# Weights that arrive already transposed, in a cross-attention and routed feed-forward kernel

## The chip, the cores and the metric

The kernel runs on one core of a Trainium2 chip. The core has a matrix engine (PE, also called TensorE; its weight loads are listed as PEld), a vector engine (DVE), a scalar engine (ACT), a general engine (POOL, which here also issues the indirect DMAs), and SP, which issues the other DMAs. Each engine works through its own list of instructions in order and waits on semaphores that other engines raise. PE writes only to eight PSUM banks; DVE and ACT carry results from there into SBUF. The metric is device time of one execution in microseconds, the median of several runs; inputs are laid out on the host before that time starts.

## The reference

There are 4 batches of 512 tokens of width 128. Each token is normalised, attends to 77 context rows (keys and values are the same array, one head, with a mask), the result is normalised and added. Then a feed-forward block follows: a shared expert for all tokens, and 8 routed experts of which each token takes the two with the highest score.

```python
x = x + xattn(layernorm(x), ctx, ctx, mask, gamma, beta)
h = layernorm(x)
out = silu(h @ Wg_s.T) * (h @ Wu_s.T) @ Wd_s.T          # shared expert, inner width 256
scores, idx = top_k(sigmoid(h @ Wr.T + rb), 2)
cw = (one_hot(idx, 8) * scores[..., None]).sum(-2)
for e in range(8):
    out = out + cw[..., e:e+1] * (silu(h @ Wg[e].T) * (h @ Wu[e].T) @ Wd[e].T)
x = x + out
```

All data is float32. Wg and Wu are 256 x 128 per expert, Wd is 128 x 256, and every product contracts over the second axis of its weight.

## The kernel before, in words

Attention runs batch by batch (b = 0 to 3). PE transposes the tokens (`turn("x", b)`), multiplies them with the context (`logits`), DVE and ACT make the softmax, PE transposes the probabilities (`turn("p", b)`) and multiplies them with the values (`values(b, half)`), and DVE normalises into the rows h (`norm`, `h_rows`, L719). POOL computes the small roots between these stages (L390, L410, L416: a power of a 128 x 4 tile) and, for batches 0 and 1, the low part of h (`remainder`, L421).

Then come the two halves of the routing. PE transposes h (`turn("h", b)`, L1043) and multiplies it with the router's weights (`router`, L1097); ACT takes the exponent; DVE finds the two best experts of each token (`best`, `picks`; the running count of tokens per expert is the scan on L760); two small products on PE (`places`, L1109 and L1111) turn the counts into places; DVE writes the places into `slot` (`slots`, L771 and L774). The first half (batches 0 and 1) is done long before the second.

POOL then scatters the rows of h into a table in DRAM that is sorted by expert, with one indirect DMA per 128 rows and per choice: 32 in all (`scatter`, L436), 16 of them for the first half. SP loads blocks of 128 table rows (`xt`), and 39 steps follow, each with one block and the weights of one expert: PE transposes the block (L1237), multiplies it with gate and up weights (L1123 to L1125), transposes the product (L1251) and multiplies it with the down weights (L1259); POOL sends the result rows back with another indirect DMA (`send`, L491). SP's loads for steps 0 to 7 wait for the first 16 scatters, those for steps 8 to 15 for the next 8, the others for the last 8. A step takes up one of 8 buffers, which is free again when the send of the step eight before has landed.

Beside the routing PE works through the shared expert (`shared_up`, `shared_down`), with DVE's products on L789 and ACT's gates on L610.

The float32 products with gate and up weights are made of three fast products: each operand is split into a rounded part (`_hi`) and the rest (`_lo`). So each expert's gate and up weights exist as `w_hi` and `w_lo`.

In this kernel the weights arrive as they lie in the reference, with rows of 128 or 256 numbers. PE transposes each 128 x 128 piece against the identity (`turn_weights`, through `turn_pieces` on L1015) into a PSUM bank, ACT copies the bank into `w_hi` or `w_down` (`take_weights`, L540, L542, L543, L545), and for the gate and up weights DVE subtracts `w_hi` from the same bank into `w_lo` (`split_weights`, L782). There are 14 such turns of 2 to 4 pieces each; the router's weight is one further piece of 8 x 128. Five of them go through the two banks that the transposes of x, p and h use in turn (the list `THROUGH` gives that order; each turn waits until the bank's user of two turns before has been copied out), the other nine through two banks that are idle by then. The order on each engine is written out by hand.

## Time and profile before

| | |
|---|---|
| median of 3 runs | 148.65 us (148.63 to 149.15) |
| the profiled execution | 147.85 us, of which the span of its instructions is 146.1 us |
| busy in the span: PE, PEld | 119.5 us (82%), 100.6 us (69%) |
| DVE, ACT, POOL | 106.3 us (73%), 74.6 us (51%), 96.0 us (66%) |
| the chain that ended last | PE 40%, POOL 21%, issue 15%, DMA 11%, ACT 4% |
| indirect DMAs on POOL | 32 scatters of 974 ns, 39 sends of 972 ns |

A busy share is an average over the whole span. Which engine sets the pace differs by stage: the table above alone doesn't tell whether time taken off PE is seen at the end. For that the timelines of POOL and of PE are read beside each other, at the place where one hands over to the other. In the timelines the first number is the start in us from the span's start, the second the time from the first instruction's start to the last one's end; the bracket at the end is the time that the engine stood idle before it and who released it. PE's ends are modelled, so the distance between two starts is the better measure of one instruction's price there. The granted clock of PE is given as a share of 2.4 GHz, and has the two levels 1.00 and 0.50.

### The profile page before, as it was taken

The page shows a single profiled execution, that of the slowest core. Times are in us where ns is not written, and L with a number is a line of the kernel's source. Part 1 is how long each engine was busy: PE and PEld are TensorE (multiplying, and loading weights), DVE is VectorE, ACT ScalarE, POOL GpSimd, SP SyncE. Part 2 cuts the span into 40 slices and gives each one's busy share as a digit, 9 for nine tenths or more (in the row PEclk, how much of TensorE's full clock was granted, in tenths as well). Part 3 has the DMA queues.
Part 4 walks back from the last instruction along what each step waited for, and adds up shares of the span by engine and source line. Part 5 has one row for each costly group of instructions (what it writes and reads, how often), then busy time and mean ns, then how long its engine had stood idle before and what let it go on. Part 6 is the DMA issues. An engine that isn't in the chain of part 4 may idle for free.

```text
span 146.1 us, 3358 instructions
## 1 busy us (share of the span) xinstructions
PE 119.5 (82%) x735; PEld 100.6 (69%) x736; DVE 106.3 (73%) x434; ACT 74.6 (51%) x231; POOL 96.0 (66%) x134
## 2 busy tenths in 40 slices
PE   6839997899699999959999959899899999982000
PEld 6729886698578979946876747788788878871000
DVE  5955969978969997946898446577767767766373
ACT  3405897967458853514764435466556556642000
POOL 7473569996697777777777777776655665768000
PEclk9965899995999999999999999999999999999555
DMA  4699990220036411163354514433223311112994
GB/s 133 157 296 303 313 294 16 63 83 0 19 109 195 143 56 52 45 162 98 99 144 133 147 44 142 112 96 103 73 73 91 91 54 43 54 38 60 323 380 171
DMA packets 21655, 18.28 MB, mean 125 GB/s; under 512 B 2576, under 2 KB 18457, under 8 KB 21641
## 3 DMA queue, kind: packets, MB, share of 16 engines
q1 hardware_dynamic: 19369, 13.40, 32.4%
q0 software_dynamic: 2272, 4.72, 9.9%
q8 instruction: 5, 0.08, 0.2%
q14 instruction: 9, 0.07, 0.2%
HBM read 10.22 MB, written 6.85 MB: 117 GB/s over the span
## 4 chain that ended last, share of the span: by engine, by line
PE 40%; POOL 21%; issue 15%; DMA 11%; ACT 4%; DVE 3%; SPq 3%; POOLq 0%; DVEq 0%
POOL table L436 15%; PE bank_X L1259 7%; PE bank_O L1123 5%; POOL results L491 5%; DMA xs<-in_x 4%; PE bank_O L1124 4%; PE bank_O L1125 4%; PE bank_O L1082 4%; DMA results<-hT,side 4%; PE bank_O L1251 3%; DMA wu_raw<-results 3%; PE bank_X L1015 2%; PE bank_L L1072 2%; PE bank_L L1097 2%; PE bank_L L1237 2%
## 5 line engine op out<-in xcount | busy, mean ns | idle before, releaser
L491 POOL DMA_INDIRECT results<-hT,side x39 | 37.9, 972 | 18.3 <-issue 15.5
L436 POOL DMA_INDIRECT table<-rows,slot x32 | 31.2, 974 | 11.3 <-issue 9.0
L1259 PE MATMUL bank_X<-w_down,xs 128*128 x156 | 24.2, 278 | 0.1
L647 ACT ACTIVATE sgT<-bank_O 128x256 f32<-128x256 f32 x39 | 15.0, 384 | 18.3 <-PE bank_O L1125 18.3
L963 DVE COPY xs<-bank_O 128x256 f32<-128x256 f32 x39 | 16.5, 422 | 6.0 <-PE bank_O L1251 3.8
L1123 PE MATMUL bank_O<-w_hi,hTt_hi 128*128 x39 | 18.9, 485 | 2.3 <-DVE hTt_lo L950 2.1
L1259 PEld LDWEIGHTS bank_X<-w_down,xs 128*128 128x128 f32 x156 | 20.4, 191 | 0.5 <-issue 0.3
L651 ACT ACTIVATE hT<-bank_X,side 128x128 f32<-128x128 f32 x39 | 14.3, 368 | 12.0 <-PE bank_X L1259 11.7
L947 DVE COPY side<-xt 128x4 f32<-128x4 f32 x39 | 7.1, 182 | 14.8 <-ACT hTt_hi L641 9.2
L957 DVE TENSOR_TENSOR xs<-sgT,bank_O 128x256 f32<-128x256 f32 x39 | 16.0, 410 | 0.7 <-ACT sgT L647 0.7
L1251 PE MATMUL bank_O<-ident,xs 128*128 128x128 f32 x78 | 15.1, 276 | 0.6 <-ACT hT L651 0.4
L1124 PE MATMUL bank_O<-w_lo,hTt_hi 128*128 x39 | 15.5, 397 | 0.0
L1125 PE MATMUL bank_O<-w_hi,hTt_lo 128*128 x39 | 15.4, 395 | 0.0
L1251 PEld LDWEIGHTS bank_O<-ident,xs 128*128 128x128 f32 x78 | 10.4, 140 | 7.3 <-DVE xs L957 2.8
L1237 PE MATMUL bank_L<-ident,xt 128*128 128x128 f32 x39 | 10.9, 279 | 2.6 <-DMA xt<-table 1.6
L641 ACT CAST hTt_hi<-bank_L 128x128 fp32r<-128x128 f32 x39 | 10.1, 260 | 4.3 <-PE bank_L L1237 4.3
L950 DVE TENSOR_TENSOR hTt_lo<-bank_L,hTt_hi 128x128 fp32r<-128x128 f32 x39 | 11.1, 285 | 0.0
L1123 PEld LDWEIGHTS bank_O<-w_hi,hTt_hi 128*128 128x128 f32 x39 | 7.3, 188 | 4.1 <-issue 3.7
L1082 PE MATMUL bank_O<-c_both,pT 77*128 77x256 f32 x32 | 8.1, 390 | 0.7 <-ACT pT L531 0.7
L1125 PEld LDWEIGHTS bank_O<-w_hi,hTt_lo 128*128 128x128 f32 x39 | 7.3, 187 | 1.8
L1237 PEld LDWEIGHTS bank_L<-ident,xt 128*128 128x128 f32 x39 | 5.6, 143 | 3.6 <-DMA xt<-table 1.9
L1123 PE MATMUL bank_O<-hT_hi,w_hi 128*128 128x512 f32 x16 | 7.8, 484 | 0.3 <-DVE xs L789 0.2
(168 smaller groups left out, 264.1 us busy)
## 6 DMA issues: line engine op xcount, KB each, us to landing
xt<-table SPq DMA_DIRECT2D x39, 66.0 KB
xs<-in_x SPq DMA_DIRECT2D x4, 256.0 KB, 5.2
wg_raw<-in_L_ffn_Wg SPq DMA_DIRECT2D x4, 256.0 KB, 5.2
wu_raw<-in_L_ffn_Wu SPq DMA_DIRECT2D x4, 256.0 KB, 5.5
wd_raw<-in_L_ffn_Wd SPq DMA_DIRECT2D x4, 256.0 KB, 5.5
rows<-rows SPq DMA_DIRECT2D x4, 256.0 KB, 2.7
wg_raw<-results SPq DMA_DIRECT2D x4, 256.0 KB, 3.9
wu_raw<-results SPq DMA_DIRECT2D x4, 256.0 KB, 4.3
```

Source lines behind the costliest of these rows:

```text
L436: pool.indirect_dma_start(out=table, out_offset=bass.IndirectOffsetOnAxis(ap=slot[:, h, k, j:j + 1], axis=0), in_=rows[:, 2 * h + j // J, ...
L491: pool.indirect_dma_start(out=results, out_offset=bass.IndirectOffsetOnAxis(ap=side[u][:, DEST - D:DEST - D + 1].bitcast(I32), axis=0), in ...
L647: act.activation(sg[u % 2], bG[u % 2][:, 0:I], ACT.Silu).then_inc(esg_d, 1)
L651: act.activation(yt[u], bY[u % 2][:, 0:D], ACT.Copy, scale=side[u][:, SCORE - D:SCORE - D + 1]).then_inc(ey_sb, 1)
L957: dve.tensor_tensor(act_a[u % 2], sg[u % 2], bG[u % 2][:, I:2 * I], ALU.mult).then_inc(ea_d, 1)
L963: dve.tensor_copy(aT[u % 2], bS[u % 2][:, 0:I]).then_inc(eaT_d, 1)
L1123: pe.matmul(to, l_hi, r_hi, start=True, stop=False)
L1124: pe.matmul(to, l_hi, r_lo, start=False, stop=False)
L1125: return pe.matmul(to, l_lo, r_hi, start=False, stop=True)
L1237: pe.transpose(bH[u % 2][:, 0:P], xt[u][:, 0:D], ident[:]).then_inc(xh_ps, 1)
L1251: ins = pe.transpose(bS[u % 2][:, c * P:(c + 1) * P], act_a[u % 2][:, c * P:(c + 1) * P], ident[:])
L1259: ins = pe.matmul(bY[u % 2][:, 0:D], aT[u % 2][:, c * P:(c + 1) * P], w_down[:, bass.ds(e * I + c * D, D)], start=(c == 0), stop=(c == IC ...
```

## The change

The host lays all weights out as the products read them, with the contracted axis first. Gate and up weights of all experts become one array of 128 x 4608, the down weights one of 128 x 2304, the router's weight one of 128 x 8. They are loaded straight into `w_up`, `w_down` and `wrT`. All of `turn_weights` is gone: 14 turns on PE with 55 transposes, and ACT's copies of the down and router weights. For each of the 9 gate and up weights ACT still rounds into `w_hi` and DVE still subtracts into `w_lo`, but both now read `w_up` in SBUF where they read a PSUM bank before. ACT's first such cast stands behind the fourth softmax's exponents where it stood ahead of them; the others keep their places in the order of ACT, those of DVE all do. The list `THROUGH` has no weights in it any more, so the transposes of p, h alternate between the two banks among themselves. SP issues 8 DMAs for the weights, of up to 512 KB each, in place of 15; the two results buffers at the end lie in `w_up`.

```diff
-        THROUGH = [("x", 0), ("c", 0), ("x", 1), ("x", 2), ("p", 0), ("x", 3), ("p", 1), ("p", 2),
-                   ("w", 0), ("w", 1), ("p", 3), ("h", 0), ("w", 2), ("h", 1), ("w", 3), ("w", 4), ("h", 2), ("h", 3)]
-        WEIGHTS = [("down", E), ("up", E), ("down", 0), ("down", 2), ("up", 0), ("up", 1), ("up", 2), ("down", 4),
-                   ("up", 3), ("up", 4), ("up", 5), ("up", 6), ("up", 7), ("down", 6)]
+        THROUGH = [("x", 0), ("c", 0), ("x", 1), ("x", 2), ("p", 0), ("x", 3), ("p", 1), ("p", 2),
+                   ("p", 3), ("h", 0), ("h", 1), ("h", 2), ("h", 3)]
+        WEIGHTS = [E] + list(range(E))
...
-            sp.dma_start(wr_raw[:], wr).then_inc(router_in, 16)
+            sp.dma_start(wrT[:], wrT_in).then_inc(router_in, 16)
...
+            sp.dma_start(w_up[:, E * 2 * I:], w_up_in[:, E * 2 * I:]).then_inc(up_in[0], 16)
+            sp.dma_start(w_down[:, E * I:], w_down_in[:, E * I:]).then_inc(down_in, 16)
             for n in range(E // 2):
-                e = 2 * n
-                sp.dma_start(wg_raw[:, e:e + 2], wg[e:e + 2].rearrange("e (c p) d -> p e c d", p=P)).then_inc(we_in[n], 16)
-                sp.dma_start(wu_raw[:, e:e + 2], wu[e:e + 2].rearrange("e (c p) d -> p e c d", p=P)).then_inc(we_in[n], 16)
-                sp.dma_start(wd_raw[:, e:e + 2], wd[e:e + 2].rearrange("e p i -> p e i")).then_inc(we_in[n], 16)
+                cols = slice(n * 4 * I, (n + 1) * 4 * I)
+                sp.dma_start(w_up[:, cols], w_up_in[:, cols]).then_inc(up_in[n + 1], 16)
+            for n in range(2):
+                cols = slice(n * E // 2 * I, (n + 1) * E // 2 * I)
+                sp.dma_start(w_down[:, cols], w_down_in[:, cols]).then_inc(down_in, 16)
...
             def take_weights(at):
-                kind, n = WEIGHTS[at]
-                act.wait_ge(w_turned, at + 1)
-                if kind == "up":
-                    ins = act.copy(w_hi[:, n * 2 * I:(n + 1) * 2 * I], bW(at)[:])
...
+                cols = slice(WEIGHTS[at] * 2 * I, (WEIGHTS[at] + 1) * 2 * I)
+                act.wait_ge(up_in[(at + 1) // 2], 16)
+                act.copy(w_hi[:, cols], w_up[:, cols]).then_inc(w_taken, 1)
...
             def split_weights(at):
...
-                    dve.tensor_tensor(w_lo[:, cols], bW(at)[:], w_hi[:, cols].bitcast(F32), ALU.subtract).then_inc(w_split, 1)
+                dve.tensor_tensor(w_lo[:, cols], w_up[:, cols], w_hi[:, cols].bitcast(F32), ALU.subtract).then_inc(w_split, 1)
...
-            def turn_weights(at):
-                kind, n = WEIGHTS[at]
-                pe.wait_ge(ws_in if n == E else we_in[n // 2], 48)
...
-                turn_pieces(bW(at), pieces).then_inc(w_turned, 1)
...
+    laid["w_up"] = np.stack([w_g, w_u]).transpose(3, 1, 0, 2).reshape(D, (E + 1) * 2 * I)
+    laid["w_down"] = w_d.reshape(E + 1, D, IC, P).transpose(3, 0, 2, 1).reshape(P, (E + 1) * I)
+    laid["w_router"] = np.asarray(inputs["L0_ffn_Wr"]).T
```

On PE, around the transposes of the third and fourth batch's probabilities (`masks` holds them) and the third batch's product with the values, the rows before are these (bank_X are the two banks of the transposes; in brackets the semaphores that an instruction waits for):

```order
L1040 MATMUL bank_X<-ident,masks 77x128 [waits pr_d,taken]
L1040 MATMUL bank_X<-ident,masks 77x128 [waits pr_d] x3
L1015 MATMUL bank_X<-ident,wd_raw 128x128 [waits router_in,taken,ws_in]
L1015 MATMUL bank_X<-ident,wd_raw 128x128
L1015 MATMUL bank_X<-ident,wr_raw 128x8
L1015 MATMUL bank_X<-ident,wg_raw 128x128 [waits taken,ws_in]
L1015 MATMUL bank_X<-ident,wg_raw 128x128
L1015 MATMUL bank_X<-ident,wu_raw 128x128 x2
L1082 MATMUL bank_O<-c_both,pT 128x256 [waits x1_d,c_ready,taken]
L1082 MATMUL bank_O<-c_both,pT 128x256 x3
L1040 MATMUL bank_X<-ident,masks 77x128 [waits pr_d,w_split,w_taken]
L1040 MATMUL bank_X<-ident,masks 77x128 [waits pr_d] x3
```

Now the same stretch reads:

```order
L1000 MATMUL bank_X<-ident,masks 77x128 [waits pr_d,taken]
L1000 MATMUL bank_X<-ident,masks 77x128 [waits pr_d] x3
L1021 MATMUL bank_O<-c_both,pT 128x256 [waits x1_d,c_ready,taken]
L1021 MATMUL bank_O<-c_both,pT 128x256 x3
L1000 MATMUL bank_X<-ident,masks 77x128 [waits pr_d,taken]
L1000 MATMUL bank_X<-ident,masks 77x128 [waits pr_d] x3
L1021 MATMUL bank_O<-c_both,pT 128x256 [waits x1_d,c_ready,taken]
L1021 MATMUL bank_O<-c_both,pT 128x256
```

The seven weight pieces between the two turns are gone, and the waits for `w_split` and `w_taken` with them: the fourth batch's turn waits only for a bank that ACT has copied.

On PE, from the last part of `values(3, 1)` behind the router's products to the end of the shared expert's first two products (the two products that give the places, L1109 and L1111, come next, and read DVE's `picked` and `gone`), before:

```order
L1082 MATMUL bank_O<-c_both,pT 128x256 x2
L1015 MATMUL bank_X<-ident,wd_raw 128x128 [waits w_split,w_taken,we_in1]
L1015 MATMUL bank_X<-ident,wd_raw 128x128 x3
L1015 MATMUL bank_X<-ident,wg_raw 128x128 [waits taken,we_in0]
L1015 MATMUL bank_X<-ident,wg_raw 128x128
L1015 MATMUL bank_X<-ident,wu_raw 128x128 x2
L1123 MATMUL bank_O<-hT_hi,w_hi 128x512 [waits h_lo_d,w_split,x1_d]
L1124 MATMUL bank_O<-hT_lo,w_hi 128x512
L1125 MATMUL bank_O<-hT_hi,w_lo 128x512
L1123 MATMUL bank_O<-hT_hi,w_hi 128x512
L1124 MATMUL bank_O<-hT_lo,w_hi 128x512
L1125 MATMUL bank_O<-hT_hi,w_lo 128x512
```

Now (L1062 to L1064 are the shared expert's products, L1048 is the first of `places`):

```order
L1021 MATMUL bank_O<-c_both,pT 128x256 x2
L1062 MATMUL bank_O<-hT_hi,w_hi 128x512 [waits h_lo_d,w_split,x1_d]
L1063 MATMUL bank_O<-hT_lo,w_hi 128x512
L1064 MATMUL bank_O<-hT_hi,w_lo 128x512
L1062 MATMUL bank_O<-hT_hi,w_hi 128x512
L1063 MATMUL bank_O<-hT_lo,w_hi 128x512
L1064 MATMUL bank_O<-hT_hi,w_lo 128x512
```

Eight weight pieces between `values(3, 1)` and the shared expert's first product are gone; that product follows directly, with the same waits.

On PE, at the turns of h of the first two batches, which the router's products (L1095, then L1097) follow, before:

```order
L1043 MATMUL bank_X<-ident,rows 128x128 [waits h_d,w_split,w_taken]
L1043 MATMUL bank_X<-ident,rows 128x128 [waits h_d] x3
L1015 MATMUL bank_X<-ident,wd_raw 128x128 [waits taken,we_in0]
L1015 MATMUL bank_X<-ident,wd_raw 128x128 x3
L1043 MATMUL bank_X<-ident,rows 128x128 [waits h_d,taken]
L1043 MATMUL bank_X<-ident,rows 128x128 [waits h_d] x3
L1095 MATMUL bank_L<-rb_b,ones 128x64 [waits sc_d,w_taken,taken]
```

Now:

```order
L1003 MATMUL bank_X<-ident,rows 128x128 [waits h_d,taken]
L1003 MATMUL bank_X<-ident,rows 128x128 [waits h_d] x3
L1003 MATMUL bank_X<-ident,rows 128x128 [waits h_d,taken]
L1003 MATMUL bank_X<-ident,rows 128x128 [waits h_d] x3
L1034 MATMUL bank_L<-rb_b,ones 128x64 [waits sc_d,router_in,taken]
```

The four pieces of a down weight between the two turns are gone. By the list `THROUGH` both turns of h went through the same bank before, since the weight's turn between them took the other; now they use one bank each, so the second turn's wait on `taken` is for an earlier copy of ACT's than the first turn's.

## Rows read from the trace of the kernel before

**Rows 1.** The page, busy time, share of the span and instructions of each engine.
```profile
PE 119.5 (82%) x735; PEld 100.6 (69%) x736; DVE 106.3 (73%) x434; ACT 74.6 (51%) x231; POOL 96.0 (66%) x134
```

**Rows 2.** Timeline of POOL from the first scatter on: start, length, line, operation, idle.
```profile
37.34 1.24 POOL L436 DMA_INDIRECT table<-rows,slot  x1 [1.95 <-DVE slot L774]
...
42.71 1.12 POOL L436 DMA_INDIRECT table<-rows,slot  x1 [0.20 <-issue]
...
58.05 0.96 POOL L436 DMA_INDIRECT table<-rows,slot  x1 [0.30 <-issue]
...
74.47 0.96 POOL L491 DMA_INDIRECT results<-hT,side  x1 [0.30 <-issue]
...
93.43 0.96 POOL L491 DMA_INDIRECT results<-hT,side  x1 [0.30 <-issue]
```

**Rows 3.** Timeline of PE at the first step, and at the product of step 11.
```profile
63.72 0.33 PE L1237 MATMUL bank_L<-ident,xt 128*128 128x128 f32 x1 [1.30 <-DMA xt<-table]
...
85.70 0.49 PE L1123 MATMUL bank_O<-w_hi,hTt_hi 128*128 x1 [1.48 <-DVE hTt_lo L950]
```

**Rows 4.** Timeline of PE ahead of the first slots.
```profile
27.33 0.60 PE L1015 MATMUL bank_X<-ident,wd_raw 128*128 128x128 f32 x4
28.25 0.66 PE L1043 MATMUL bank_X<-ident,rows 128*128 128x128 f32 x4 [0.32 <-ACT hT L533]
...
29.20 1.95 PE L1097 MATMUL bank_L<-wrT,hT 128*128 128x8 f32 x16
31.00 1.11 PE L1082 MATMUL bank_O<-c_both,pT 77*128 77x256 f32 x4
31.95 0.60 PE L1015 MATMUL bank_X<-ident,wd_raw 128*128 128x128 f32 x4
...
32.85 0.78 PE L1123 MATMUL bank_O<-hT_hi,w_hi 128*128 128x512 f32 x1
...
35.89 0.51 PE L1111 MATMUL bank_L<-gone,ones 128*128 128x64 f32 x2
```

**Rows 5.** Timeline of POOL ahead of its first scatter.
```profile
26.20 1.01 POOL L416 TENSOR_TENSOR r<-v,minus_half 128x4 f32<-128x4 f32 x1
...
34.12 1.27 POOL L421 TENSOR_TENSOR hT_lo<-hT,hT_hi 128x512 fp32r<-128x512 f32 x1
```

**Rows 6.** Timeline of DVE: first half's routing, and the second half's scan.
```profile
27.24 1.12 DVE L719 TENSOR_SCALAR rows<-base,mv,r 128x128 f32<-128x128 f32 x4 [0.21 <-POOL r L416]
...
31.44 0.20 DVE L730 TENSOR_SCALAR key<-ex 128x64 f32<-128x64 f32 x1 [0.76 <-ACT ex L567]
...
34.14 1.41 DVE L760 TENSOR_TENSOR_SCAN gone<-going,picked 128x72 f32<-128x72 f32 x1
...
36.43 0.29 DVE L771 TENSOR_TENSOR atk<-pick,bank_L 128x128 f32<-128x128 f32 x1 [0.52 <-PE bank_L L1111]
...
50.13 0.31 DVE L760 TENSOR_TENSOR_SCAN gone<-going,picked 128x72 f32<-128x72 f32 x1
```

**Rows 7.** Busy time by microsecond: PE, PEld, DVE, ACT, POOL; then PE's clock, DMA.
```profile
8.00:9.00 1.00, 0.00 (x0) 0.00 (x0) 0.97 (x4) 0.00 (x0) 0.84 (x1) 0.87 0.98 261
...
31.00:32.00 1.00, 1.00 (x7) 0.85 (x7) 0.52 (x6) 0.22 (x1) 0.83 (x3) 1.00 0.00 0
...
34.00:35.00 1.00, 1.00 (x4) 0.81 (x3) 0.97 (x2) 1.00 (x1) 1.00 (x2) 0.50 0.00 0
...
36.00:37.00 1.00, 0.83 (x7) 0.59 (x6) 0.53 (x3) 0.13 (x1) 0.00 (x0) 0.97 0.00 0
```

**Rows 8.** Chain of waits: products at either clock; start, length to the next.
```profile
11.04 3.33 PE bank_L L1072 x16
...
33.62 0.43 PE bank_O L1124
...
45.42 0.79 PE bank_L L1097 x8
...
86.19 0.24 PE bank_O L1124
```

**Rows 9.** Timeline of DVE and of POOL: two subtractions beside scatters.
```profile
46.11 1.28 DVE L725 TENSOR_TENSOR hT_lo<-hT,hT_hi 128x512 fp32r<-128x512 f32 x2
...
46.66 0.96 POOL L436 DMA_INDIRECT table<-rows,slot  x1 [0.30 <-issue]
47.92 0.96 POOL L436 DMA_INDIRECT table<-rows,slot  x1 [0.30 <-issue]
```

More of the change, by code:

```diff
@@ L56, with bass_xattn_moe @@
 SOONER = 3
-def bass_xattn_moe(nc, x, ctx_in, mask, gamma, beta, wg_s, wu_s, wd_s, wg, wu, wd, wr, rb, out):
+def bass_xattn_moe(nc, x, ctx_in, mask, gamma, beta, w_up_in, w_down_in, wrT_in, rb, out):
     table = nc.dram_tensor("table", [TABLE, ROW], F32).ap()
@@ L240, in bass_xattn_moe @@
         mask_in = [sem(f"mask_in{b}") for b in range(B)]
-        we_in = [sem(f"we_in{n}") for n in range(E // 2)]
-        c_in, affine_in, router_in, ws_in = sem("c_in"), sem("affine_in"), sem("router_in"), sem("ws_in")
+        up_in = [sem(f"up_in{n}") for n in range(1 + E // 2)]
+        c_in, affine_in, router_in, down_in = sem("c_in"), sem("affine_in"), sem("router_in"), sem("down_in")
         zeroed, const_ready, iotas, const_f = sem("zeroed"), sem("const_ready"), sem("iotas"), sem("const_f")
@@ L583, in _ @@
             take("p", 2)
+            exponent(3)
             take_weights(0)
-            exponent(3)
-            take_weights(1)
             take("p", 3)
@@ L626, in _ @@
             take_y(0)
-            take_weights(9)
+            take_weights(4)
             shared_gate(5)
-            take_weights(10)
-            take_weights(11)
+            take_weights(5)
+            take_weights(6)
             shared_gate(6)
             take_y(1)
-            take_weights(12)
+            take_weights(7)
             shared_gate(7)
-            take_weights(13)
+            take_weights(8)
             def turn_tokens(s, u, r):
@@ L928, in _ @@
             scores(1)
[L929 removed]
+            split_weights(6)
             plan_rows(0)
[L931 removed]
+            split_weights(7)
             shared_product(6)
@@ L1017, in turn_pieces @@
                 return ins
[L1019 to L1025 removed]
             def turn(kind, n):
                 at = nth(kind, n)
[L1029 removed]
+                if at >= 2:
+                    pe.wait_ge(taken, at - 1)
                 if kind == "x":
@@ L1044, in turn @@
                     ins.then_inc(turned, 1)
[L1046 to L1065 removed]
             def logits(b):
[L1068 removed]
+                pe.wait_ge(taken, max(nth("x", b), nth("c", 0)) + 1)
                 if b >= 2:
@@ L1330 @@
     arrays, args = {}, []
-    for name in _INS:
-        a = np.ascontiguousarray(inputs[name])
+    laid = {name: inputs[name] for name in _INS}
+    routed = [np.asarray(inputs[f"L0_ffn_W{k}"]) for k in "gud"]
+    shared = [np.asarray(inputs[f"L0_ffn_W{k}_s"])[None] for k in "gud"]
+    w_g, w_u, w_d = (np.concatenate([r, s]) for r, s in zip(routed, shared))
+    laid["w_up"] = np.stack([w_g, w_u]).transpose(3, 1, 0, 2).reshape(D, (E + 1) * 2 * I)
+    laid["w_down"] = w_d.reshape(E + 1, D, IC, P).transpose(3, 0, 2, 1).reshape(P, (E + 1) * I)
+    laid["w_router"] = np.asarray(inputs["L0_ffn_Wr"]).T
+    laid["router_bias"] = inputs["L0_ffn_rb"]
+    for name, values in laid.items():
+        a = np.ascontiguousarray(values)
         arrays[f"in_{name}"] = a
```

117 lines of the change are left out of this document (25 added, 92 removed).

## The prediction

> **What bounds the kernel now.** The busy shares come first, and they mislead: PE is busy for 82% of the span and POOL for 66% [rows 1], so taking work off PE looks like time won. The timeline of POOL, read next, says otherwise. From the first scatter at 37.34 us POOL does nothing but indirect DMAs, and apart from one pause behind the third of them for a root of the fourth batch, it does so without a gap: the one at 42.71 and the one at 93.43 are 40 instructions apart, 50.72 / 40 = 1.268 us each, and the idle time between two is always about 0.30 "issue", which waits for nobody [rows 2]. Thirty-two scatters and the first sends stand in this row, whatever PE does. The timeline of PE is read beside it. Before the first step PE stands idle for 1.30 us until a block of the table has landed, and before the product of step 11 for 1.48 us until DVE has its operand [rows 3], which DVE could write only when the send of step 3 had freed its buffer. So from 37 to about 93 us POOL leads and PE follows; the steps after that are PE's, but they start when POOL lets them. The whole rest of the run hangs on one moment: when DVE writes the first half's slots, and POOL's first scatter can start.
>
> What leads to that moment is read backwards. The slot's first operation (36.43) waits for PE's second product of places, at 35.89 [rows 6, 4]. That one needs two things that come almost together. PE itself has just come from the shared expert's first six products, which start at 32.85, behind eight transposes of weights [rows 4]. And DVE's scan must be done, which runs from 34.14 to 35.55 [rows 6]. The scan stands in a chain from the router: its products start at 29.20 and take 1.95 [rows 4], DVE goes on at 31.44 when ACT's exponent is there, and reaches the scan 2.70 later [rows 6].
>
> **The change part by part.** Transposes behind the first slots. Of the 14 turns nine stand there; each costs about what the four at 31.95 cost until the next work of PE, (32.85 - 31.95) / 2 = 0.45 [rows 4], so 9 x 0.45 = 4.1 us of PE. All of it lies under POOL's row: PE waits longer ahead of the first step, 1.30 + 4.1 = 5.4 us at least. At the end this is worth nothing.
>
> That idle time has a price of its own. In the microsecond from 8 to 9 PE did nothing, and its granted clock fell from 1.00 to 0.50 (from 2.4 GHz to 1.2): the mean is 0.87 [rows 7]. It will be at the lower level when the steps begin. A product costs 0.43 there against 0.24 [rows 8]. If five microseconds of work go by before it rises, some 2.2 us are lost, and PE's wait at step 11 (1.48) takes up the most of it. The bounds are 0 and 2.2 - 1.48 = 0.7; I take 0, since other, smaller waits lie before step 11, and keep 0.7 for the range.
>
> Transposes ahead of the first slots. The seven pieces behind the third batch's probabilities and the four between the two turns of h leave PE earlier, but the second turn of h needs DVE's rows, written from 27.24 to 28.36, and those start when POOL's root (26.20 to 27.21) is done [rows 5, 6], which the change doesn't touch. The turn itself starts at 28.25 after 0.32 of waiting for ACT [rows 4]; now it waits for the last of these rows instead, and ends about 0.25 earlier. That is all that comes through of eleven pieces. With the router's work as before, the scan would start at 33.89.
>
> The eight transposes at 31.95 are 0.90 us directly ahead of the shared expert's first product [rows 4]. PE is ready for the places' second product 0.25 + 0.90 = 1.15 earlier, but the scan isn't. It takes 1.41 us in the first half and 0.31 in the second, for the same shape [rows 6]; beside the long one POOL runs its subtraction into hT_lo, 34.12 to 35.39 [rows 5], and the scan ends 0.16 after it. The scan is held for as long as that subtraction lasts. POOL's time for it is unmoved. If the scan comes behind it again, it ends at 35.5, the second product starts at 35.55 to 35.60 in place of 35.89, and with PE at full clock takes 0.1 less: slots 0.3 to 0.45 earlier.
>
> The clock speaks against even that. PE ran at 1.00 in the microsecond from 31 and at 0.50 in that from 34; the shared expert's first products were done at the low level, and it rose again behind them, in that from 36 [rows 7]. Before it fell, PE had been at transposes and at the router's products of eight columns. In the changed kernel there is less on PE in this stretch, so I expect it to fall earlier, somewhere in the router. The trace has no router product at the low level; the nearest is L1072 with 3.33 / 16 = 0.21 a product, against 1.95 / 16 = 0.12 for the router's at the high one [rows 8, 4]. If half of the router's 16 run low, the chain is 8 x 0.09 = 0.7 later, the scan and the two comparisons ahead of it meet POOL's subtraction anyhow, values(3, 1), 0.95 now (31.95 - 31.00 [rows 4]), costs 0.95 x 0.19 / 0.24 = 0.75 more, and of the 1.15 that PE had won nothing is left: slots 0.3 to 0.45 later. I take the middle of these two, a shift of 0.
>
> ACT and DVE. ACT loses six copies and casts from SBUF; it is busy for 51% [rows 1]. DVE's nine subtractions keep their places. Neither sets POOL's row. Their sum is 0; how a subtraction with two SBUF operands gets on with POOL is a rival below. Loads: fewer and larger pieces in the order of before, behind the inputs; no wait for a weight stands in the chain before, and what comes last now, the routed experts' down weights, is read in the steps only. 0.
>
> The sum is made against the profiled execution: 147.85 + 0 = 147.85. The median of the runs is 148.65, 0.80 above it, and the clock's fall in a place that differs from run to run may be a part of that. I put the shift on the median: 148.6 us.
>
> At one place a page speaks against the change. The Trainium skill, "SBUF — State Buffer", section "SBUF: two separate sides", says that DVE and GpSimd (POOL) share a pair of SBUF ports under an exclusive lock, that a DVE operation with two SBUF inputs asks for it against a GpSimd one that reads SBUF, and that the loser stands still for the whole instruction. The scan beside POOL's subtraction agrees with it (1.41 against 0.31). Two subtractions with two SBUF inputs ran beside scatters, 1.28 for both, while the scatters kept 0.96 and their distance of 1.26 [rows 9]: here the trace shows no lock. By the rule the sum would grow as the third rival says; by the rows it doesn't.
>
> **The rivals.** First, the scan overtakes. At full clock through the router it would start at 33.89, 0.23 ahead of POOL's subtraction, and take 0.31: done at 34.2. Then PE decides: 1.15 earlier with its six products at the low clock; at the high one (6 x 0.19 = 1.1 more) DVE is late again, and the second product starts at 34.25, 1.65 earlier. Time: 148.65 - 1.15 or 1.65 = 147.5 or 147.0. For it speaks the margin, against it that it needs the clock up where PE has less to do than before. Chance 0.2.
>
> Second, and on the other side: the clock falls ahead of the router and stays down. Then all 16 products cost 0.09 more, 1.45 us, values(3, 1) 0.8 more and the six products after it stay at 0.43. PE is later by 1.45 + 0.8 - 1.15 = 1.1 at the places. It decides as soon as PE gets there behind 35.9. Time: 149.75. For it: PE idles between its turns from 21 to 28 more than before. Against it: the third and fourth batch's products with the values stay in that stretch. Chance 0.15.
>
> Third (the page's rule above would make it so), DVE's subtractions and POOL's scatters shut each other out. Eight of the nine stand beside scatters, at 0.64 to 0.68 each (half of 1.28 [rows 9] is the lower): 8 x 0.66 = 5.3 us on POOL's row, 153.9 us. Against it: the same two rows. Chance 0.05.
>
> Fourth, PE leads where I say that POOL does: then the 4.1 us count, 144.5 us. Against it: 40 scatters and sends at an even distance. Chance 0.05.
>
> The forecast, a shift within 0.45 either way, keeps 0.55.
>
> **How the numbers follow.** About 0.5%, 0.74 us, is what a measurement of this kernel can tell from no change. The forecast lies within it; a tail of 0.02 of it on the fast side goes beyond. Faster: 0.2 + 0.05 + 0.02 = 0.27. Slower: 0.15 + 0.05 = 0.20. The same: 0.53. The range reaches from the middle of the first rival, 147.2, to the second with the bound of 0.7 for the clock at the first step half added, 149.75 + 0.35 = 150.1; it leaves out the third, the fourth and the fast half of the first, 0.2 together. The forecast's own range is 148.1 to 149.1.
>
> **What would show it.** The first scatter in the changed profile: its start against 37.34 is the whole change of the time, within 0.3. POOL's distances of 1.26 up to the nineties show the bound; a scatter of over 1.1 beside a subtraction of DVE's speaks for the third rival. The scan's length (0.31 or over 1) tells the first rival from the forecast; the granted clock while the router runs tells the second. PE's idle time ahead of the first step must be over 5 us, and the wait at step 11 shorter than 1.48. If the first scatter starts at the same time and the end comes much earlier, the reading of POOL's row is wrong.

## The result: the changed kernel is slower

The changed kernel takes 152.38 us in the median of 4 runs (151.11 to 154.47), the kernel before 148.64 on the same chip: a ratio of 1.022, 95% interval 1.013 to 1.030. The prediction was 148.6 us with a range up to 150.1; both were exceeded. On the chips used later, executions of one kernel lie far apart (the kernel before from 144.89 to 161.52 us on one of them); ratios leave disturbed executions out (where too few are left there is none), medians don't, and the experiments below are therefore read by stages of the trace. The profiled execution took 153.01 us with a span of 151.2, against 147.85 and 146.1. The page of the changed kernel, busy time and PE's clock:

```profile
PE 122.8 (81%) x680; PEld 102.7 (68%) x681; DVE 105.9 (70%) x434; ACT 72.2 (48%) x225; POOL 97.4 (64%) x134
...
PEclk9999999955869965999699999999999999999555
```

PE has 55 instructions fewer than in [rows 1] and is busy for 3.3 us longer: it works at its low clock more often (mean granted clock 0.894, before 0.927). POOL's timeline shows where the end went; it answers to [rows 2]:

```profile
38.51 1.24 POOL L416 DMA_INDIRECT table<-rows,slot  x1 [0.90 <-DVE slot L743]
...
50.37 1.46 POOL L416 DMA_INDIRECT table<-rows,slot  x1 [0.30 <-issue]
...
54.66 1.46 POOL L416 DMA_INDIRECT table<-rows,slot  x1 [0.30 <-issue]
...
60.22 1.35 POOL L416 DMA_INDIRECT table<-rows,slot  x1 [0.31 <-issue]
63.55 0.96 POOL L416 DMA_INDIRECT table<-rows,slot  x1 [1.97 <-issue]
...
79.58 0.96 POOL L471 DMA_INDIRECT results<-hT,side  x1 [1.17 <-ACT hT L620]
```

The even row of before is broken. The first scatter is 1.17 us later (38.51 against 37.34). Three scatters take 1.46, 1.46 and 1.35 in place of 0.96: 1.39 us. Ahead of the second half's first scatter (63.55) POOL stands for 1.97 in place of 0.30: 1.67. Ahead of the first send it waits 1.17 in place of 0.30: 0.87. Together 5.10 us, the difference of the spans (151.2 - 146.1). The first scatter's 1.17 is in two parts. DVE writes the second batch's rows of h, which the turn transposes, from 27.80 where [rows 6] has 27.24, so 0.56 of it was there before the routing began:

```profile
27.80 1.12 DVE L688 TENSOR_SCALAR rows<-base,mv,r 128x128 f32<-128x128 f32 x4 [0.20 <-POOL r L396]
```

This start differs from execution to execution (26.75 in e1 and 24.25 in e9 below, the second of them the same kernel as this), so the 0.56 isn't shown to come from the change. From these rows to the first scatter it is 10.10 us before and 10.71 now: 0.61 of the loss lies there.

The late first scatter and the gap ahead of 63.55 have different causes. PE ahead of the first scatter answers to [rows 4], its clock (after the engines' busy time) to [rows 7]:

```profile
28.29 1.01 PE L1003 MATMUL bank_X<-ident,rows 128*128 128x128 f32 x4 [0.31 <-DVE rows L688]
...
29.59 2.84 PE L1036 MATMUL bank_L<-wrT,hT 128*128 128x8 f32 x16
```

```profile
30.00:31.00 1.00, 1.00 (x8) 1.00 (x8) 1.00 (x7) 0.57 (x1) 1.00 (x2) 0.72 0.84 233
31.00:32.00 1.00, 1.00 (x6) 1.00 (x6) 0.23 (x4) 0.00 (x0) 0.92 (x1) 0.50 0.15 35
```

The second turn of h starts where it did (28.29, before 28.25), but the granted clock falls to 0.50 (1.2 GHz) inside the router's 16 products: they take 2.84 us where they took 1.95. In the kernel before it fell after 32. The turn itself is no fixed mark: in the changed kernel it starts 0.49 behind the start of DVE's rows and then stands on them one after another, before it started 1.01 behind them, held by a copy of ACT's.

The rest comes from ACT and DVE. ACT's timeline, then DVE's:

```profile
47.64 1.28 ACT L541 ACT_TABLE_LOAD   x1
48.94 0.22 ACT L541 ACTIVATE ex<-bank_L 128x64 f32<-128x64 f32 x1
49.06 0.61 ACT L520 CAST w_hi<-w_up 128x512 fp32r<-128x512 f32 x1
...
58.91 0.60 ACT L581 ACTIVATE sgT<-bank_O 128x512 f32<-128x512 f32 x1 [5.26 <-PE bank_O L1064]
59.40 1.13 ACT L520 CAST w_hi<-w_up 128x512 fp32r<-128x512 f32 x2
```

```profile
49.70 0.69 DVE L749 TENSOR_TENSOR w_lo<-w_up,w_hi 128x512 fp32r<-128x512 f32 x1 [2.94 <-ACT w_hi L520]
50.31 1.28 DVE L694 TENSOR_TENSOR hT_lo<-hT,hT_hi 128x512 fp32r<-128x512 f32 x2
51.52 0.31 DVE L699 TENSOR_SCALAR key<-ex 128x64 f32<-128x64 f32 x1
...
54.61 0.68 DVE L749 TENSOR_TENSOR w_lo<-w_up,w_hi 128x512 fp32r<-128x512 f32 x1
...
60.05 0.69 DVE L749 TENSOR_TENSOR w_lo<-w_up,w_hi 128x512 fp32r<-128x512 f32 x1 [2.14 <-ACT w_hi L520]
...
62.59 0.18 DVE L712 TENSOR_SCALAR rows<-score 128x16 f32<-128x16 f32 x1
```

DVE stands for 2.94 us for a cast that ACT makes only behind the second half's exponent and its table load. The weights had long landed. In the old order this cast stood directly behind the one before it. A second wait, 2.14 us at 60.05, is of the same kind: the cast of expert 4 at 59.40 stands behind a gate that waits for PE until 58.91, and in the old order it stood ahead of that gate. Everything of the second half on DVE, up to the scores at 62.59 that POOL's scatter waits for, is late with the two.

### The profile page after: what moved, and what is told of

Same layout as the page of the kernel before. It is cut to its first block, busy times and chain, and to the rows that moved or that the text cites. A ratio compares the mean times of both kernels' runs of the same rounds, so it can differ in the third digit from the quotient of the medians.

```text
span 151.2 us, 3221 instructions
## 1 busy us (share of the span) xinstructions
PE 122.8 (81%) x680; PEld 102.7 (68%) x681; DVE 105.9 (70%) x434; ACT 72.2 (48%) x225; POOL 97.4 (64%) x134
## 3 DMA queue, kind: packets, MB, share of 16 engines
HBM read 10.22 MB, written 6.85 MB: 113 GB/s over the span
## 4 chain that ended last, share of the span: by engine, by line
PE 53%; DVE 10%; issue 10%; DMA 9%; POOL 7%; ACT 5%; SPq 4%; DVEq 0%; POOLq 0%
PE bank_O L1062 8%; PE bank_X L1185 8%; PE bank_O L1063 7%; PE bank_O L1064 7%; PE bank_O L1177 4%; DMA xs<-in_x 4%; PE bank_X L1093 3%; POOL results L471 3%; DMA w_up<-results 3%; PE bank_O L1021 3%; PE bank_L L1036 2%; PE bank_L L1163 2%; PE bank_L L1011 2%; PE bank_X L1003 2%; DMA results<-hT,side 1%
## 5 line engine op out<-in xcount | busy, mean ns | idle before, releaser
L416 POOL DMA_INDIRECT table<-rows,slot x32 | 32.6, 1018 | 11.9 <-issue 10.4
L1062 PE MATMUL bank_O<-w_hi,hTt_hi 128*128 x39 | 19.2, 491 | 0.6 <-DVE hTt_lo L917 0.4
L1064 PE MATMUL bank_O<-w_hi,hTt_lo 128*128 x39 | 15.5, 397 | 0.0
L581 ACT ACTIVATE sgT<-bank_O 128x512 f32<-128x512 f32 x8 | 4.8, 599 | 13.0 <-PE bank_O L1064 13.0
L1021 PE MATMUL bank_O<-c_both,pT 77*128 77x256 f32 x32 | 9.4, 436 | 1.5 <-ACT pT L511 1.5
L749 DVE TENSOR_TENSOR w_lo<-w_up,w_hi 128x512 fp32r<-128x512 f32 x9 | 6.1, 681 | 6.3 <-ACT w_hi L520 6.3
L1062 PE MATMUL bank_O<-hT_hi,w_hi 128*128 128x512 f32 x16 | 9.4, 585 | 1.3 <-DVE base L675 0.9
L1093 PE MATMUL bank_X<-w_down,xs 128*128 128x128 f32 x64 | 9.3, 307 | 0.0
```

The source lines that it names most:

```text
L416: pool.indirect_dma_start(out=table, out_offset=bass.IndirectOffsetOnAxis(ap=slot[:, h, k, j:j + 1], axis=0), in_=rows[:, 2 * h + j // J, ...
L1021: ins = pe.matmul(bO[2 * (b % 2) + half][:, (j % 2) * 2 * D:(j % 2 + 1) * 2 * D], pT[:, b, j * P:(j + 1) * P], c_both[:, b].rearrange("t n ...
L1062: pe.matmul(to, l_hi, r_hi, start=True, stop=False)
L1064: return pe.matmul(to, l_lo, r_hi, start=False, stop=True)
```

## The experiments

Two theories were put up first. Theory 1: the cost is an order on ACT. The description of the change says that the other casts keep their places. They don't: the list of weights had entries for down weights among those for up weights, and when these went, the calls `take_weights(n)` were numbered anew and a wrong one was dropped. Behind the first gate, where the casts of experts 1 and 2 stood, one call is left, and the call at the end, which had been a down weight's, was kept. From expert 2 on, every up-cast stands one place later on ACT, and DVE's subtractions kept theirs. (The cast that the description does move, the shared expert's, stands behind the fourth softmax's exponents in both kernels; what stood ahead of them was the copy of a down weight.) Theory 2: the cost is PE's clock, which falls for want of the transposes. A third came from the three long scatters: each begins just behind the start of a DVE operation that reads both operands from SBUF (50.31, 54.61, 60.05). The first of these is the subtraction of h, which read SBUF before as well and has only moved.

Three stretches of the traces tell them apart: from the start of PE's second turn of h to the first scatter, from there to the 32nd scatter, and from there to the end. The starts, in us, and the time of the router's 16 products:

| kernel | turn of h | 1st scatter | 32nd | span | to 1st | 1st to 32nd | router |
|---|---|---|---|---|---|---|---|
| before | 28.25 | 37.34 | 83.31 | 146.1 | 9.09 | 45.97 | 1.95 |
| changed | 28.29 | 38.51 | 88.46 | 151.2 | 10.22 | 49.95 | 2.84 |
| e1 | 27.24 | 37.46 | 83.51 | 146.5 | 10.22 | 46.05 | 2.78 |
| e2 | 27.59 | 38.76 | 86.97 | 150.6 | 11.17 | 48.21 | 2.56 |
| e3 | 32.56 | 41.12 | 87.16 | 151.3 | 8.56 | 46.04 | 1.95 |
| e4 | 26.67 | 36.92 | 82.99 | 146.7 | 10.25 | 46.07 | 3.22 |
| e5 | 27.56 | 36.33 | 84.59 | 148.6 | 8.77 | 48.26 | 1.95 |
| e6 | 27.78 | 36.76 | 82.87 | 146.1 | 8.98 | 46.11 | 1.95 |
| e7 | 32.12 | 41.54 | 88.17 | 151.2 | 9.42 | 46.63 | 2.20 |
| e8 | 28.21 | 37.18 | 84.35 | 147.5 | 8.97 | 47.17 | 1.95 |
| e9 | 24.74 | 36.19 | 84.12 | 147.1 | 11.45 | 47.93 | 3.58 |
| e10 | 27.79 | 38.05 | 84.32 | 148.3 | 10.26 | 46.27 | 3.22 |
| e11 | 36.58 | 47.39 | 93.88 | 156.8 | 10.81 | 46.49 | 3.58 |
| e12 | 27.81 | 36.29 | 82.30 | 146.3 | 8.48 | 46.01 | 1.95 |

From the 32nd scatter to the end each has 62.7 to 64.1 us, the kernel before 62.8 and the changed one 62.7: nothing of the loss is there. Since the turn's own start moves, the first stretch is better compared from the start of DVE's rows: 10.10 before, 10.71 in the changed kernel and in e1, 10.74 in e4, 10.76 in e10, 11.94 in e9, and 9.87, 9.85 and 9.36 in e6, e8 and e12.

**e1, the order undone.** On ACT:

```diff
             shared_gate(0)
             take_weights(2)
+            take_weights(3)
...
             router_exponent(1)
-            take_weights(3)
+            take_weights(4)
...
             take_y(0)
-            take_weights(4)
-            shared_gate(5)
             take_weights(5)
+            shared_gate(5)
             take_weights(6)
+            take_weights(7)
...
             take_y(1)
-            take_weights(7)
-            shared_gate(7)
             take_weights(8)
+            shared_gate(7)
```

> The changed kernel with one edit: ACT's casts of the routed gate and up weights go back to the places they had before (expert 2 directly behind expert 1's, and so on; the last cast ahead of the last gate). Theory 1 (the hand-written order: in the change each cast from expert 2 on slid one place back, so DVE's third expert subtraction stands 2.9 us for ACT, and the second half's routing is late): that wait goes, POOL's wait of 1.97 us ahead of the second half's scatters and its wait of 1.17 ahead of the first send go, together 2.5 us: 150.0 us against about 152.4, with the first scatter still near 38.5. Theory 2 (PE's clock, lost with the transposes): DVE's wait goes but PE still idles and its products stay at 0.43 us in the fifties, so most of POOL's waits stay: 151.5 us or more. Theory 3 (SBUF ports): scatters of 1.35 to 1.46 us stay where a subtraction of DVE's began just ahead of them, two to four of them, about 0.5 us each.

Median 149.3 us (148.0 to 150.09), the kernel before beside it 148.74; ratio 1.019 (1.012 to 1.027). DVE and POOL in its trace:

```profile
45.64 0.68 DVE L749 TENSOR_TENSOR w_lo<-w_up,w_hi 128x512 fp32r<-128x512 f32 x1
...
48.17 0.20 DVE L699 TENSOR_SCALAR key<-ex 128x64 f32<-128x64 f32 x1 [0.65 <-ACT ex L541]
...
57.32 0.18 DVE L712 TENSOR_SCALAR rows<-score 128x16 f32<-128x16 f32 x1
```

```profile
37.46 1.24 POOL L416 DMA_INDIRECT table<-rows,slot  x1 [0.97 <-DVE slot L743]
...
54.37 1.03 POOL L416 DMA_INDIRECT table<-rows,slot  x1 [0.30 <-issue]
...
59.50 0.96 POOL L416 DMA_INDIRECT table<-rows,slot  x1 [0.30 <-issue]
```

The 2.94 us are gone, the scores are there 2.00 us ahead of the second half's first scatter (57.50 against 59.50), and the row of scatters takes 46.05, before 45.97. Of the long scatters one of 1.03 is left, where two to four were expected. PE runs at the low clock between them here too (the changed kernel's clock over the span 0.894, this one's 0.892), and it doesn't matter to the row. What is left is the first stretch: 10.22. How much it costs isn't settled: 0.4 us by the spans of the profiles, 0.56 by the medians, 1.9% by the ratio.

**e2, transposes put back** into a free bank, 55 of them at the old places, results unused:

```diff
             turn("p", 2)
+            pe.wait_ge(const_ready, 4)
+            spare(7)
...
             turn("h", 0)
+            spare(4)
...
             values(3, 1)
+            spare(8)
```

> The changed kernel with 55 transposes of a constant put back on PE at the places where the weights' transposes stood; nobody reads them. Theory 1: DVE's wait for the cast of expert 2 stays (2.9 us), and with it most of POOL's waits: 151 us or more. Theory 2: PE keeps the high clock where it did before, the first scatter comes back to about 37.3 and the products in the fifties cost 0.24: 149.3 us. Theory 3 alone would change nothing: 152.4.

Median 152.4 (149.97 to 155.83), ratio 1.009 (1.004 to 1.014). The second stretch is 48.21, with POOL's gap still there:

```profile
62.52 0.96 POOL L416 DMA_INDIRECT table<-rows,slot  x1 [1.88 <-issue]
```

So the transposes don't bring the row back, against theory 2. Nor do they bring the first scatter back to 37.3: it starts at 38.76, the router is partly at the low clock (2.56), and the first stretch takes 11.17. The time alone would not have told: the ratio is smaller than in e1, the median larger.

**e3, both.**

> Both edits: ACT's casts at their old places and the 55 idle transposes on PE. Theories 1 and 2 together leave only what theory 3 costs (about 1.4 us of longer scatters): 150.0 us with theory 3, 148.6 without it. If neither theory is right it stays near 152.

Median 152.09 of 4 (147.94 to 153.05), no ratio. The row is whole (46.04). In the profiled execution the clock stood at 0.50 from 12 to 28 us, so all came about 4 us later, and it had risen when the router came: the first stretch, with PE at full clock up to the scatter, takes 8.56. As a test of the sum of the two the time is inconclusive.

**e4, the order undone and DVE subtracting from PSUM.** ACT copies the weights of experts 1 to 7 into a bank first:

```diff
+                    act.copy(bW(at)[:], w_up[:, cols]).then_inc(w_bank, 1)
                 act.copy(w_hi[:, cols], w_up[:, cols]).then_inc(w_taken, 1)
...
-                dve.tensor_tensor(w_lo[:, cols], w_up[:, cols], w_hi[:, cols].bitcast(F32), ALU.subtract).then_inc(w_split, 1)
...
+                whole = bW(at)[:] if at >= 2 else w_up[:, cols]
+                dve.tensor_tensor(w_lo[:, cols], whole, w_hi[:, cols].bitcast(F32), ALU.subtract).then_inc(w_split, 1)
```

> ACT's casts at their old places, and for the weights from expert 1 on ACT also copies them into a PSUM bank that is idle (7 copies of 0.59 us more on ACT), from which DVE subtracts, as before the change; nothing else. Against the order edit alone: theory 3 says that no scatter is longer than 1.0 us beside a subtraction of a weight any more, 0.5 to 1.4 us faster; without theory 3 the same or a little slower, since ACT has 4.1 us more to do.

Median 149.37 of 4 (147.36 to 156.87), no ratio. That is no faster than e1 (149.3), in whose row held scatters cost 0.07 only, so the time tests nothing here. In the row, 46.07, no scatter is held by these subtractions. One began where it would have been, DVE and POOL:

```profile
60.00 0.68 DVE L764 TENSOR_TENSOR w_lo<-bank_L,w_hi 128x512 fp32r<-128x512 f32 x1
```

```profile
60.14 0.95 POOL L420 DMA_INDIRECT table<-rows,slot  x1 [0.30 <-issue]
```

**e5, the kernel before with ACT's up-casts one place later**, the error alone:

```diff
             take_weights(5)
-            take_weights(6)
             shared_gate(1)
...
             router_exponent(1)
+            take_weights(6)
             take_weights(7)
-            take_weights(8)
...
             take_y(0)
-            take_weights(9)
+            take_weights(8)
             shared_gate(5)
+            take_weights(9)
             take_weights(10)
-            take_weights(11)
...
             take_y(1)
-            take_weights(12)
+            take_weights(11)
             shared_gate(7)
+            take_weights(12)
             take_weights(13)
```

> The kernel before, with nothing changed but ACT's order: the up-casts of experts 2 to 7 stand one place later, where the changed kernel has them. All transposes stay. Two stretches are read: from PE's second turn of h to the first scatter (9.09 us before, 10.22 in the changed kernel), and from the first scatter to the 32nd (45.97 before, 49.95 in the changed kernel). Theory 1 (the order of ACT's casts stretches the row of scatters): the first stretch stays near 9.1, the second grows to 47.5 to 50, and the time by 2 to 4 us. Theory 2 (the clock, for want of the transposes, does it all): both stretches as before, no change of the time. Here PE also waits longer for a bank ahead of each later turn of weights, which can add to the second stretch.

Median 150.98 of 4 (148.98 to 156.08), before 148.69, no ratio. DVE, then POOL:

```profile
46.54 0.69 DVE L782 TENSOR_TENSOR w_lo<-bank_O,w_hi 128x512 fp32r<-128x512 f32 x1 [1.96 <-ACT w_hi L540]
```

```profile
36.33 1.24 POOL L436 DMA_INDIRECT table<-rows,slot  x1 [1.65 <-DVE slot L774]
...
60.30 0.96 POOL L436 DMA_INDIRECT table<-rows,slot  x1 [2.21 <-issue]
```

With all transposes in place and the router at full clock, the order alone opens a gap at the same place (2.21) and takes the second stretch to 48.26, 2.29 over before. The first stretch stays short. Theory 1 holds; PE's longer waits for banks are a part of this run that the changed kernel doesn't have.

**e6, two moves on PE on top of e1**, for the first stretch:

```diff
             turn("h", 0)
+            values(3, 1)
             turn("h", 1)
             router(0)
             router(1)
-            values(3, 1)
             shared_up(0, 0)
-            shared_up(0, 1)
             places(0)
+            shared_up(0, 1)
             counts(0)
```

> The changed kernel with ACT's casts at the places of before, and two moves on PE: the second half of the values' product of batch 3 stands between the two turns of h and not behind the router, and the places' products stand ahead of the second of the shared expert's first two products. Theory 2 says that what is left of the loss lies ahead of the first scatter, where PE runs at its low clock: 10.2 us from the second turn of h to the first scatter. With the moves DVE's chain decides there (router, exponent, 2.1 us of comparisons, scan): 7.7 to 9.0 us, the row of scatters as before (46.0), and the time 1.2 to 2.5 us under that of the kernel with the order alone: 147 us. If the stretch ahead of the first scatter doesn't set the end, it shrinks and the time stays at 149.

Median 148.99 of 12 (145.31 to 158.89), before 148.69, ratio 0.987 (0.981 to 0.993). The clock now holds through the router (1.95), but the first stretch is 8.98, not 7.7: DVE's scan, then POOL:

```profile
33.63 1.44 DVE L729 TENSOR_TENSOR_SCAN gone<-going,picked 128x72 f32<-128x72 f32 x1
```

```profile
33.63 1.27 POOL L401 TENSOR_TENSOR hT_lo<-hT,hT_hi 128x512 fp32r<-128x512 f32 x1
```

They start in the same hundredth of a us, and the scan takes 1.44 where it needs 0.31, as in [rows 6]. Part of what PE gained went to the scan.

**e7, six products of ones** (`keep_warm` of 3, 2 and 1) ahead of values(2, 0), values(3, 0) and the second turn of h, on top of e1. **e8, e6 and e7 together** (without the last of the six).

> The changed kernel with ACT's casts at the places of before, and six small products of ones (0.24 us each) into a free bank in PE's idle time ahead of the turns of h. Theory 2: if PE's idle time there is what lets the clock fall inside the router, it now falls later or not, the 16 products of the router take 1.95 us in place of 2.8, and the first scatter comes 8.6 to 9.3 us behind the second turn of h (10.2 without): time about 148. If the clock falls as before, 10.2 and 149.3.

> The last two together. By theory 2 the two don't add, since both take the low clock off the same stretch: 7.7 to 8.7 us from the second turn of h to the first scatter, and 146.5 to 147.5 us; no faster than the moves alone if these already free the stretch of PE.

e7: median 150.58 of 13, ratio 1.002 (0.995 to 1.008); the clock fell in the router, but late (2.20), and the first stretch is 9.42, both a little short of what was expected. Its profiled execution had the clock at 0.50 from 12 to near 28 us, like e3's, so it compares badly with the others. e8: 149.55 of 12, ratio 1.022 (1.011 to 1.032): slower than e6 by the ratios and by 0.56 us in the medians, with the same first stretch (8.97). Its second stretch is longer. DVE, then POOL:

```profile
50.25 0.68 DVE L749 TENSOR_TENSOR w_lo<-w_up,w_hi 128x512 fp32r<-128x512 f32 x1
...
59.78 0.68 DVE L749 TENSOR_TENSOR w_lo<-w_up,w_hi 128x512 fp32r<-128x512 f32 x1
```

```profile
50.30 1.47 POOL L416 DMA_INDIRECT table<-rows,slot  x1 [0.30 <-issue]
...
59.91 1.39 POOL L416 DMA_INDIRECT table<-rows,slot  x1 [0.30 <-issue]
```

The same subtractions fall elsewhere between the scatters: with two more of 1.12 and 1.06 they cost about 1.2 us, the growth of the stretch over before (47.17 against 45.97). Whether e8's whole loss against e6 is this isn't shown.

**e9, the changed kernel again; e10, e1 again**, on one chip.

> The changed kernel as it is, again, beside the three that follow. Its loss came in three pieces: first scatter about 1.1 us later behind the second turn of h, 1.4 us of scatters that begin just behind a DVE subtraction with both operands in SBUF, and 2.5 us of gaps in POOL's row from DVE's late chain. If that is how it loses, the stretch from the second turn of h to the first scatter is again 10 to 11 us, that from the first scatter to the 32nd 48.5 to 50.5, and the time 3 to 5 us over that of the next kernel. If it was one odd execution, both stretches come out at 9.1 and 46.0.

> The changed kernel with ACT's casts at the places of before, again, on the same chip as the other three. Theory 1: the row of scatters takes 46.0 to 47.3 us, what is over 46.0 being scatters that begin within half a us behind a start of a DVE subtraction from SBUF; ahead of it 10.2 us (or 9 where the clock holds through the router). 2.5 to 4 us faster than the changed kernel.

e9: median 152.16 of 6, ratio 1.029 (1.020 to 1.037). Its profiled execution was an early one (turn of h at 24.74), and both stretches are long again, 11.45 and 47.93, though the first is longer and the second shorter than expected, with the gap (59.74, 1.64) and four long scatters. e10: 149.84 of 6 (149.47 to 150.09), ratio 1.013 (1.006 to 1.019), 10.26 and 46.27; its one held scatter, DVE and POOL:

```profile
61.05 0.68 DVE L749 TENSOR_TENSOR w_lo<-w_up,w_hi 128x512 fp32r<-128x512 f32 x1
```

```profile
61.29 1.27 POOL L416 DMA_INDIRECT table<-rows,slot  x1 [0.30 <-issue]
```

By the medians the order is worth 2.3 us (152.16 - 149.84), by the ratios 1.6%; 2.5 to 4 us were expected, and e9's six times reach from 149.02 to 152.96. In the row of the two profiles it is 1.66 us (47.93 - 46.27).

**e11, e6 and POOL waits for the scan** before its second subtraction; **e12, the same with e4's bank.**

```diff
             values_root(3)
+            pool.wait_ge(gone_d, 1)
             remainder(1)
```

> The kernel with the order of before and the two moves on PE, and POOL now waits for DVE's scan before its second subtraction into hT_lo. If the scan takes 1.44 us there only because POOL's subtraction runs beside it, it now takes 0.31, and the first scatter comes 7.4 to 7.9 us behind the second turn of h in place of 8.98: 1.1 to 1.5 us off the time, 145 to 147.5. If the scan's length has another cause, it stays at 1.4 and the added wait costs POOL up to 1.3 us more.

> The same, and ACT also copies the weights of all experts but the first two (the shared one and expert 0) into a PSUM bank, from which DVE subtracts in place of SBUF: seven copies of 0.6 us more on ACT. Theory 3 (a scatter that begins while DVE subtracts two SBUF operands is held until that ends): no scatter over 1.05 us beside these subtractions, however they fall, and the row of scatters takes 46.0 to 46.1. Against the kernel above: as much faster as that one has long scatters, 0 to 1.3 us. If ACT's copies are late for DVE, gaps appear in the row and it is slower.

e11: median 147.94 of 14, before 148.83, ratio 0.993 (0.988 to 0.998). Its profiled execution is not one to read the first stretch from (the clock was at 0.50 all through it). e12: 148.17 of 6 (144.93 to 148.97), no ratio; by the median it is not faster than e11. Its row takes 46.01, with no scatter over 1.05 but the two that are long in every kernel (the first, and the one behind the pause). Its first stretch is 8.48, less than half of the gain expected. DVE, then POOL:

```profile
33.65 0.31 DVE L742 TENSOR_TENSOR_SCAN gone<-going,picked 128x72 f32<-128x72 f32 x1
...
34.14 1.22 DVE L725 TENSOR_SCALAR rows<-score 128x16 f32<-128x16 f32 x1
35.26 0.27 DVE L753 TENSOR_TENSOR atk<-pick,bank_L 128x128 f32<-128x128 f32 x1
```

```profile
34.04 1.28 POOL L405 TENSOR_TENSOR hT_lo<-hT,hT_hi 128x512 fp32r<-128x512 f32 x1 [0.35 <-DVE gone L742]
```

The scan is short, as expected (0.31 in e11 too), but now the scores behind it, 0.18 elsewhere, are held until POOL's subtraction ends (1.22 in both), and the slots stand behind them. The wait moved the hold by one instruction. With the transposes gone, e11 is 4.2 us faster than the changed kernel on the same chip (152.16 - 147.94) and, by the ratios, e6 and e11 are about 1% faster than the kernel before; by the medians e6 is level with it and e11 0.6% below, so that either is faster isn't settled.

## Why the prediction was wrong, step by step

**ACT and DVE, "Their sum is 0": the step that failed.** It rested on the description of the change, "the others keep their places in the order of ACT", which the order of the instructions contradicts; it was read for PE only. The waits that this opened cost 1.67 and 0.87 us in the profile, and DVE, late, met three scatters with its subtractions (1.39); putting the order back takes the second stretch from 49.95 to 46.05 (e1), and the wrong order alone takes it from 45.97 to 48.26 (e5).

**The shift of the first slots, 0 between -0.45 and +0.45.** Measured +1.17, of which 0.61 lies behind DVE's rows of h. The mechanism was named, a clock that falls inside the router, but the slow half of the forecast was too small: half of the router at the low clock, 0.7, and values(3, 1) 0.75 more. Counted from the rows, the router began 0.17 earlier (forecast 0.25) and took 0.89 more, values(3, 1) took 0.55 more, the eight transposes 0.90 less, as forecast, and the six products behind them 0.21 more, which the forecast left out: the second product of places came 0.57 later. The second rival had PE 1.1 us late there, with all of the router at the low clock and 1.45 for it; on the axis of the profile it was 1.13 late (37.02 against 35.89), but 0.56 of that was there when DVE wrote the rows, so the agreement is luck. That rival had a chance of 0.15. Five profiles with the transposes gone and nothing in their place (the changed kernel, e1, e4, e9, e10) show 2.78 to 3.58 us for the router; three with the values' product between the turns of h (e6, e8, e12) 1.95. That what PE does there moves the fall is supported by this, not settled: e2's 11 transposes ahead of the router got to 2.56, and e3, e7 (six products, 2.20) and e11 had come there out of a long stretch at the low clock. The first rival's mark came as well, a scan of 0.31 at 35.44, and was worth nothing, since PE was late.

**The third rival, subtractions and scatters that shut each other out.** The prediction set it aside for two rows [rows 9]. These could not show it: of the two subtractions there, the first began 0.55 us ahead of a scatter and the second when that scatter was running already. Over all traces, 21 scatters began 0.05 to 0.48 behind the start of such a subtraction, and each ended 1.51 to 1.53 behind that start (in e8, 50.25 and 51.77, 59.78 and 61.30; in e10, 61.05 and 62.56); so at 0.55 a scatter of 0.96 is just free. One that was already running was longer by 0.07 at most. With one operand in a bank 8 scatters began 0.04 to 0.36 behind the start, and took 0.95 or 0.96. The Trainium skill, "SBUF — State Buffer", section "SBUF: two separate sides", gives the pair of SBUF ports that DVE and POOL share to whichever starts first. The traces agree in these 21, and in the scan behind the start of POOL's subtraction (1.41); in one scatter they don't (the last section). In the rival the price was wrong: not 0.66 for each of eight, but up to 0.5 for those that meet, 1.39 in all. In the forecast the condition was wrong: the subtractions' place between the scatters was taken as harmless at every offset.

**POOL's row sets the end.** Right: 1.17 + 1.39 + 1.67 + 0.87 on that row are the whole 5.10, and the 4.1 us of transposes behind the first slots didn't shorten it. But "the whole change of the time, within 0.3" at the first scatter was wrong, since the row can also be stretched from inside.

**The clock at the first step, 0 within 0 and 0.7.** PE was to stand for 5.4 us or more ahead of the first step; it stood for 3.21, and with the order undone (e1) for 1.83. What the transposes freed had gone before: from the first scatter to the first step PE was busy for 23.49 us in e1 and for 23.91 before, at a mean granted clock of 0.88 against 1.00. In the changed kernel the clock fell at the first step (0.50 from 72 to 74), and the first send was 0.87 late, behind the late subtractions. In e1 the clock held there, and the stretch from first scatter to first send is 37.20, before 37.13: the sum's 0 is met, but not by the way that the forecast took to it. The loads, also taken as 0, were right as far as the rows show: ACT's late cast stands behind its own exponent, not behind a DMA.

## What to carry to other kernels

When entries leave a list that is walked by number, look at what each number now means on every engine that uses it, and compare the orders of all of them, not only of the engine that loses work. An engine that has half its time free can still set the end through one late instruction, if another engine waits for it in order. A row that shows two operations side by side shows that they don't disturb each other at that offset, and at no other. And a stretch is best measured from a mark that the change doesn't move.

## What the runs showed of the hardware

**Half a microsecond decides the price of a meeting.** A scatter's length beside a subtraction from SBUF is 1.52 less the time since that began: 1.46 at 0.05, 1.39 at 0.13, 1.27 at 0.24. So a move elsewhere that shifts DVE by a few tenths costs or saves up to half a us per scatter: in e8's row 1.20 more than before, in e6's 0.14. One scatter that began 0.01 behind such a start, in e6, was not held (0.96); there the subtraction took 0.74 in place of 0.68.

**How long the clock stays low differs from execution to execution.** In e11's profiled execution, busy time of PE and then, after the other engines, the clock:

```profile
8.00:10.00 2.00, 0.00 (x0) 0.00 (x0) 1.21 (x5) 0.00 (x0) 1.46 (x2) 1.00 0.95 271
...
12.00:14.00 2.00, 2.00 (x11) 2.00 (x11) 1.59 (x7) 0.88 (x6) 0.95 (x3) 0.50 1.00 354
...
48.00:50.00 2.00, 1.95 (x5) 1.57 (x6) 2.00 (x11) 0.27 (x1) 1.58 (x2) 0.50 0.10 34
...
52.00:54.00 2.00, 1.97 (x13) 1.42 (x11) 1.35 (x6) 1.69 (x3) 1.74 (x2) 1.00 0.41 131
```

After PE had waited for the third block of tokens it stayed at 0.50 from 12 to 51 us, with PE busy for 35.59 of these 39, and the span was 156.8 us in place of e6's 146.1. In e1 and e6 it fell between 8 and 10 us and rose near 16, in e3 and e7 it fell between 10 and 12, as here, and rose near 28. Why it rose so late here, the runs don't show.
